# Rows of small tables found by two digits of the row number

### Which function is being tuned?

```python
e = jnp.stack([tbl_f[ids[:, f]] for f in range(16)], axis=1)        # (1024, 16, 16)
A = jnp.repeat(x0, 16, axis=1)                                      # x0: (1024, 39, 16)
Bm = jnp.repeat(e, 39, axis=2).reshape(1024, 16 * 39, 16)
z = jnp.einsum('bnh,bnd,nk,khd,kd->bkh', A, Bm, alpha, w, hv[..., 0])
h = jnp.concatenate([z.reshape(1024, 256), dense_ctx], axis=1)
h = jnp.maximum(h @ W_top1 + b_top1, 0.0)                           # 272 x 512
h = jnp.maximum(h @ W_top2 + b_top2, 0.0)                           # 512 x 256
y = h @ W_top3
```

### What was edited?

The row number of a small table is split in two digits: its place in a block of 125 rows, and the number of the block. VectorE works out the first digit at the start for all samples. One one-hot is made for each table (not for each slot) and each half of the samples, by VectorE straight from PSUM for the first half and by ScalarE for the second. TensorE multiplies it with all blocks of its table at once, tile by tile, for three tables at a time (a part), so that 8 or 10 candidate rows stand side by side in PSUM. VectorE then chooses: it compares the distance of the row number from each block's middle with half a block, multiplies the candidates by that, and sums over the blocks (`choose`). A window now waits for the choices of its own tile. The tiles run in natural order, with one lookup in each of the steps that LOOK_UP names, and the loads of x0 and the steps of the last tile are ordered anew. The coefficients are computed for each half of the output partitions with half the columns, and copied in two parts instead of five. The diff is cut to its core; removed lines that stand in the printed kernel are mostly left out.

```diff
-    ACT_SLOTS = (6, 10)
-    AHEAD = 6
-    ORDER = [(0, 0), (0, 1), (0, 2), (1, 0), (1, 1), (1, 2), (0, 3), (1, 3), (0, 4), (1, 4)]
-    ORDER += [(t, g) for t in range(2, T) for g in range(G)]
+    def parts_needed(g):
+
+        return max([of_small.index(f) // PART + 1 for h in range(g + 1) for f in fields_of(h) if f in of_small])
+
+    assert (NS, G) == (6, 5) and all(gathered(g) for g in range(G)) and MOST * D <= 4 * P
+
+    ORDER = [(t, g) for t in range(T) for g in range(G)]
     AT_STEP = {step: k for k, step in enumerate(ORDER)}
-
-    def act_slots(half):
-        return range(AT[NS] - ACT_SLOTS[half], AT[NS])
+    LOOK_UP = {(1, 1): (2, 0), (1, 4): (2, 1), (2, 1): (3, 0), (2, 4): (3, 1), (3, 1): (4, 0), (3, 2): (4, 1),
+               (3, 4): (5, 0), (4, 1): (5, 1), (4, 2): (6, 0), (4, 4): (6, 1), (5, 1): (7, 0), (5, 4): (7, 1)}
...
-        tab3 = sb("tab3", [LP, SLOTS, 3, D], BF16)
-        ids_rows16 = sb("ids_rows16", [NS, B], F16)
-        pick_sb = sb("pick_sb", [NS, NS], F16)
-        ids_bc = sb("ids_bc", [LP, NS, B], F16)
-        distance = sb("distance", [LP, HB], F16)
-        onehot = sb("onehot", [LP, SLOTS, HB], BF16)
+        tab3 = sb("tab3", [LP, 3, SLOTS, D], BF16)
+        rows_in = sb("rows_in", [NS * T, P], I32)
+        quotient = sb("quotient", [NS * T, P])
+        rows16 = sb("rows16", [NS * T, P], F16)
+        pick_sb = sb("pick_sb", [NS * T, NS * T], F16)
+        distance = sb("distance", [LP, NS, HB], F16)
+        onehot = sb("onehot", [LP, NS, B], BF16)
+        apart = sb("apart", [P, T, SLOTS])
+        apart_sq = sb("apart_sq", [P, T, SLOTS])
+        chosen = sb("chosen", [P, MOST, D])
...
             load_x0(0, range(GA), s_xa)
+            load_x0(0, range(GA, G), s_xb)
             load_x0(1, range(GA), s_xa)
-            load_x0(0, range(GA, G), s_xb)
-            load_x0(1, range(GA, G), s_xb)
...
+            def spread_rows(n, half):
+
+                if half and n < 2:
+                    pe.wait_ge(oh_ready, 3 if n == 0 else 2)
+                elif half:
+                    pe.wait_ge(distance_ready, n - 1)
                 for c in range(T2):
-                    for j in range(AT[n], AT[n + 1]):
-                        last = nc.tensor.matmul(oh_bank[:, c, :, :], onehot[:, j, c * P:(c + 1) * P],
-                                                tab3[:, j, :, :], start=(j == AT[n]), stop=(j == AT[n + 1] - 1))
-                last.then_inc(oh_done, 1)
+                    row = n * T + half * T2 + c
+                    last = nc.tensor.matmul(bc_bank(n, half)[0:LP, c, :],
+                                            pick_sb[:, row:row + 1].broadcast_to([NS * T, LP]), rows16[:],
+                                            start=True, stop=True)
+                last.then_inc(bc_done, 1)
+
+            def look_up(t, part):
+
+                if t < T2:
+                    pe.wait_ge(oh_ready, PARTS[part].stop)
+                else:
+                    pe.wait_ge(act_oh_ready, PARTS[part].stop)
+                pe.wait_ge(tab_ready, part + 1)
+                if 2 * t + part >= 1:
+                    pe.wait_ge(chosen_ready, 2 * t + part)
+                for n in PARTS[part]:
+                    for s in range(3):
+                        last = nc.tensor.matmul(rows_of(n), onehot[:, n, t * P:(t + 1) * P],
+                                                tab3[:, s, AT[n]:AT[n + 1], :], start=(s == 0), stop=(s == 2))
+                last.then_inc(lk_done, 1)
...
-                                                wbd[:, n % 2, :, :], start=(n == 0), stop=(n == 3),
-                                                skip_group_check=True)
-                last.then_inc(coef_done, 1)
+                                                wbd[:, n % 2].rearrange("p (c h) k -> p h c k", h=2)[:, h],
+                                                start=(n == 0), stop=(n == 3), skip_group_check=True)
+                if g in (0, G - 1):
+                    last.then_inc(coef_done, 1)
...
+            for t in range(1, T - 1):
+                for g in range(G if t < T - 2 else GA):
+                    z_sum(t, g)
+                    window(*ORDER[AT_STEP[t, g] + 2])
                     if g == 0:
+                        layer1(t - 1, 0)
+                        if t >= 2:
+                            layer3(t - 2)
                     elif g == 1:
+                        layer1(t - 1, 1)
                     elif g == 2:
+                        if t == 1:
+                            pe.wait_ge(s_w2, 16)
+                            pe.wait_ge(s_w3, 32)
+                        layer2(t - 1, 0)
                     elif g == 3:
+                        layer2(t - 1, 1)
                     else:
+                        dense1(t)
+                    if (t, g) in LOOK_UP:
+                        look_up(*LOOK_UP[t, g])
+            t = T - 1
+            z_sum(t - 1, 3)
+            z_sum(t - 1, 4)
+            layer2(t - 2, 1)
+            dense1(t - 1)
+            layer1(t - 1, 0)
+            window(t, 0)
+            layer1(t - 1, 1)
+            window(t, 1)
+            layer3(t - 2)
+            z_sum(t, 0)
+            layer2(t - 1, 0)
+            window(t, 2)
+            z_sum(t, 1)
+            layer2(t - 1, 1)
+            dense1(t)
+            window(t, 3)
+            z_sum(t, 2)
+            window(t, 4)
+            layer3(t - 1)
+            z_sum(t, 3)
+            z_sum(t, 4)
...
+            def make_onehot(n):
+                dve.wait_ge(bc_done, n + 1)
+                nc.vector.tensor_scalar(onehot[:, n, 0:HB], flat(bc_bank(n, 0)[0:LP]), own_row[0:LP], None,
+                                        ALU.is_equal).then_inc(oh_ready, 1)
...
+            def blocks():
+
+                dve.wait_ge(s_small_ids, 16)
+                for n, width, count in ((0, 10, 1), (1, 8, 3), (4, 10, 2)):
+                    assert all(small[m][1] == width for m in range(n, n + count))
+                    run = slice(AT[n], AT[n + count])
+                    nc.vector.tensor_tensor(
+                        apart[:, :, run].rearrange("p t (n j) -> p t n j", j=width),
+                        ids_small_sb[:, :, n:n + count].unsqueeze(3).broadcast_to([P, T, count, width]),
+                        middle[:, run].rearrange("p (n j) -> p n j", j=width).unsqueeze(1)
+                        .broadcast_to([P, T, count, width]), ALU.subtract).then_inc(apart_ready, 1)
+                dve.wait_ge(apart_ready, 3)
+                nc.vector.tensor_tensor(apart_sq[:], apart[:], apart[:], ALU.mult).then_inc(block_ready, 1)
+
+            def choose(t, part):
+
+                dve.wait_ge(lk_done, 2 * t + part + 1)
+                if 2 * t + part >= 1:
+                    dve.wait_ge(e_taken, 2 * (2 * t + part))
+                if (t, part) == (0, 0):
+                    dve.wait_ge(block_ready, 1)
+                own = slots_of(part)
+                count = own.stop - own.start
+                nc.vector.scalar_tensor_tensor(
+                    out=chosen[:, 0:count, :], in0=apart_sq[:, t, own].unsqueeze(2).broadcast_to([P, count, D]),
+                    scalar=0.25 * LP * LP, in1=flat(lk[:])[:, 0:count * D].rearrange("p (s d) -> p s d", d=D),
+                    op0=ALU.is_lt, op1=ALU.mult).then_inc(chosen_ready, 1)
+                e_t = e_sb[:, t, 0:Q].rearrange("p (f d) -> p f d", d=D)
+                dve.wait_ge(chosen_ready, 2 * t + part + 1)
+                for fields in ([slice(0, 1), slice(1, 3)] if part == 0 else [slice(3, 4), slice(4, 6)]):
+                    own_f = of_small[fields]
+                    step = own_f[-1] - own_f[0] if len(own_f) > 1 else 1
+                    width = small[fields.start][1]
+                    first = AT[fields.start] - own.start
+                    nc.vector.tensor_reduce(e_t[:, own_f[0]:own_f[-1] + 1:step, :],
+                                            chosen[:, first:first + width * len(own_f), :]
+                                            .rearrange("p (n j) d -> p n d j", j=width),
+                                            AX.X, ALU.add).then_inc(e_taken, 1)
...
+            nc.vector.tensor_scalar(quotient[:], rows_in[:], 0.5 * (LP - 1), 1.0 / LP, ALU.subtract,
+                                    ALU.mult).then_inc(rows_ready, 1)
+            dve.wait_ge(rows_ready, 1)
+            nc.vector.tensor_scalar(quotient[:], quotient[:], ROUND, ROUND, ALU.add,
+                                    ALU.subtract).then_inc(rows_ready, 1)
+            dve.wait_ge(rows_ready, 2)
+            nc.vector.scalar_tensor_tensor(out=rows16[:], in0=quotient[:], scalar=-float(LP), in1=rows_in[:],
+                                           op0=ALU.mult, op1=ALU.add).then_inc(rows_ready, 1)
...
+            choose(0, 0)
             product(0, 0)
+            choose(0, 1)
             product(0, 1)
+            choose(1, 0)
             product(0, 2)
+            product(0, 3)
+            product(0, 4)
```

(202 more changed lines are left out.)

258 lines of the change are left out of this document (56 added, 202 removed).

### What does the profiler show before the change?

How to read it: one execution, slowest core, us unless ns; L and a number is a source line. 1 busy time by engine, 2 the same in 40 slices (tenths; PEclk the granted TensorE clock), 3 DMA queues, 4 the chain that set the end, 5 groups by cost and what they waited for, 6 DMA issues and landing times.

```text
span 121.3 us, 3776 instructions
## 1 busy us (share of the span) xinstructions
PE 107.8 (89%) x1563; PEld 80.7 (67%) x1563; DVE 84.3 (69%) x158; ACT 59.1 (49%) x150; POOL 77.2 (64%) x85
## 2 busy tenths in 40 slices
PE   6999988589878999998659979999999999989992
PEld 2344455456556578797448959788787787778881
DVE  0599618799995999837977798595775776245321
ACT  1659709298822253469998771322522532322230
POOL 1877777677777767777677776767777676300000
PEclk9999999999999999999995899999999999999999
DMA  3999999994958599781920493849989610000000
GB/s 55 305 384 393 396 399 386 244 168 91 405 111 326 166 319 374 212 336 9 319 46 5 80 403 93 329 92 392 377 246 398 267 19 6 5 8 0 0 0 1
DMA packets 7641, 24.76 MB, mean 204 GB/s; under 512 B 2306, under 2 KB 4738, under 8 KB 5576
## 3 DMA queue, kind: packets, MB, share of 16 engines
q1 hardware_dynamic: 4752, 23.33, 54.0%
q0 software_dynamic: 2560, 0.66, 4.8%
q10 hardware_dynamic: 312, 0.53, 1.5%
HBM read 24.51 MB, written 0.00 MB: 202 GB/s over the span
## 4 chain that ended last, share of the span: by engine, by line
PE 52%; ACT 10%; issue 3%; DVE 3%; DVEq 0%; ACTq 0%
PE hp L364 13%; PE zp L331 13%; PE hp L390 11%; ACT distance L674 5%; PE win L325 4%; PE lk L300 3%; PE hp L359 3%; DVE x_sb L573 3%; ACT onehot L678 3%; PE hp L427 2%; ACT e_both L701 1%; PE hp L331 1%; PE lk L331 1%; PE zp L390 1%; ACT h_sb L716 1%
## 5 line engine op out<-in xcount | busy, mean ns | idle before, releaser
L270 POOL DMA_INDIRECT e_sb<-in_tbl,ids_sb x80 | 76.8, 960 | 26.3 <-issue 24.1
L573 DVE TENSOR_TENSOR x_sb<-x_rep,win 128x1024 f32<-128x1024 f32 (+1 forms) x41 | 48.1, 1187 | 13.3 <-PE win L325 11.7
L550 DVE TENSOR_SCALAR onehot<-ids_bc,params_sb 125x512 bf16<-125x512 f16 x92 | 28.7, 376 | 0.0
L331 PE MATMUL zp<-x_sb,coef 128*32 128x128 f32 x520 | 21.8, 283 | 1.2 <-DVE x_sb L573 1.0
L364 PE MATMUL hp<-z_sb,w_sb 128*128 128x128 f32 x128 | 19.1, 296 | 0.3 <-ACT z_sb L708 0.3
L716 ACT ACTIVATE h_sb<-hp,params_sb 128x128 f32<-128x128 f32 x30 | 9.4, 363 | 19.6 <-PE hp L364 19.6
L364 PEld LDWEIGHTS hp<-z_sb,w_sb 128*128 128x128 f32 x128 | 16.3, 200 | 3.0 <-issue 2.4
L325 PE MATMUL win<-ident,e_both 128*128 128x128 f32 x40 | 12.0, 303 | 6.7 <-ACT e_both L701 6.5
L701 ACT COPY e_both<-e_sb 128x128 f32<-128x128 f32 x40 | 11.3, 295 | 12.2 <-DVE e_sb L559 10.6
L390 PE MATMUL hp<-h_sb,w_sb 128*128 128x128 f32 x120 | 17.1, 286 | 0.1
L331 PEld LDWEIGHTS zp<-x_sb,coef 128*32 128x32 f32 x520 | 12.3, 110 | 5.8 <-issue 2.4
(11 more groups left out here) (42 smaller groups left out, 63.5 us busy)
## 6 DMA issues: line engine op xcount, KB each, us to landing
x_rep<-in_r_x_a SPq DMA_DIRECT2D x8, 1536.0 KB
x_rep<-in_r_x_b SPq DMA_DIRECT2D x8, 1024.0 KB
e_sb<-in_tbl,ids_sb POOLq DMA_INDIRECT x80, 2.8
alpha_sb<-in_alpha SPq DMA_DIRECT2D x1, 768.0 KB, 7.0
w_sb<-in_w_top_z SPq DMA_DIRECT2D x1, 512.0 KB, 18.3
w_sb<-in_w_top SPq DMA_DIRECT2D x1, 512.0 KB
x_sb<-in_tab_small ACTq DMA_DIRECT2D x1, 432.0 KB, 3.4
alpha_sb<-in_alpha SPq DMA_DIRECT2D x1, 192.0 KB, 4.2
```

What stands on the lines that cost most here:

```text
L270: pool.indirect_dma_start(e_sb[:, t, f * D:(f + 1) * D], None, tables[f], bass.IndirectOffsetOnAxis(ids_sb[:, t, f:f + 1], 0))\
L331: last = nc.tensor.matmul(z_part(t, zh)[32 * c:32 * c + 32], coef[:, g, 4 * zh + c, :, :].rearrange("p h k -> p (h k)"), x_sb[:, AT_STEP[t ...
L550: last = nc.vector.tensor_scalar(onehot[:, j, :], ids_bc[:, n, half * HB:(half + 1) * HB], slot_row[0:LP, j:j + 1], None, ALU.is_equal)
L573: nc.vector.tensor_tensor(x_sb[:, k % G, pairs.start:pairs.stop, :], x_rep[:, t % 2, g, pairs.start:pairs.stop, :], win[k % 3][:, 0, :].un ...
```

### How long did it take before?

| what | value |
|---|---|
| median of three timed executions | 124.17 us (124.02 to 128.3) |
| profiled execution, its own time | 123.07 us |
| its span in the trace | 121.3 us |
| TensorE busy | 107.8 us (89%), 1563 matmuls |
| VectorE busy | 84.3 us (69%), 158 instructions |
| ScalarE busy | 59.1 us (49%) |
| GpSimd busy | 77.2 us (64%) |
| granted TensorE clock, mean over the span | 0.986 |
| window copy on ScalarE, transposition on TensorE, mean of one | 0.295 us, 0.303 us |

### Faster or slower?

Faster: a run takes 3.1% less time than it did.

The changed kernel takes 120.31 us (median of four timed executions, 119.64 to 120.88), the kernel before 125.07 us beside it. The ratio is 0.969, with a 95% interval of 0.962 to 0.975: faster by 3.1%. The profiled execution took 120.74 us, its span is 118.9 us.

What follows compares the result with a forecast made beforehand. The 80 gathers were taken to bound the changed kernel: 107.5 us at their end, then 8.2 us perhaps less 0.5, and 0.7 queued work, span near 116, plus 2.9 to the timed median: 118.8 us, range 116.5 to 122.5.

Steps and rivals of the forecast that it cites:

- the gathers set the pace: From tile 3 or 4 on, gathers of tile t landing near 3.2 + 12.5(t + 1) + 2.8 us make TensorE wait.
- the end is that of the gathers: At the kernel's end: last landing 105.9 us, then window copy and transposition, half a product and semaphores, giving 107.5 us.
- the first product: At the start: the first product should begin near 17.5 instead of 22.2 us.
- the first half held by VectorE: Up to the fourth tile of the kernel before: VectorE makes 92 one-hots in 28.7 us between products of 1.19 us.
- the work queued behind the windows: Near the end, after the last gather: work queued behind the windows was to cost about 0.7 us.
- the span of 116: Whole changed kernel: the span from start to end was put near 116 us.
- The 2.8 us of the prediction: For each gather, including the last: the data was to land some 2.8 us after its issue.
- 2.9 us between span and time: On top of the span near 116 us: 2.9 us added to reach the timed median of 118.8 us.
- A choice with its two sums: New work on VectorE: 16 choices and their sums at an estimated 1.2 us, with five products 8.5 us a tile.
- Tile 1: Early in the changed kernel: tile 1 was to start near 27.5 us.
- TensorE alone: Without waits for gathers: TensorE at 10 us a tile would end near 105 us.
- The rival: Tiles 4 to 7: waits at gathers lower TensorE's clock, 13.4 us a tile, time 127 us; chance of slower 0.07.

### Why was the prediction nearly right?

**The main cause.** The kernel before was held by TensorE, which came late to its steady pace because one-hots had to be made for every slot first; the changed kernel is held by the 80 gathers, for which the kernel before had waited 0.8 us in all. Two results show it. With 16 of the 80 gathers left out, the changed kernel took 111.7 instead of 120.3 us, while the kernel before gained only 2% by the same cut. And in the kernel before, making one one-hot for each table instead of one for each slot gave 0.6% with all gathers (not distinguishable from nothing) and, together with the 16 gathers left out, 7.2%; in the traces 5.1 us of that come from the one-hots, and 2.9 us from a faster start of that one execution. The gain of 3.1% is what the kernel before had left between its own pace and that of the gathers.

**What held.** The prediction said that from tile 3 or 4 on the gathers set the pace and that the end is that of the gathers; window copies that had waited 0.8 us for gathers wait 29.8 us, and the chain of waits is made of gathers up to 89.5 us. It put the first product at 17.5 us, and it started at 17.9. It held the narrower coefficients and the new work on VectorE for affordable: with the coefficient matmuls run twice the time was 120.2 us, unchanged, and with 16 gathers left out the chain of waits from 40 to 99 us is TensorE's alone.

On the kernel before, the prediction named the wrong engine: it had the first half held by VectorE, which makes 92 one-hots in 28.7 us. ScalarE makes the other 16, each in two instructions, and these are the ones on the chain of waits, which the profile follows back to 36 us: 5.5 + 3.0 us between 53 and 71 us, of the kind

```profile
53.13 0.62 ACT distance L674
...
53.77 0.73 ACT onehot L678
```

while VectorE's are not on it. The runs cut both together, so that they don't tell the two apart.

**The term that was off: the work queued behind the windows.** The prediction let the last of the 80 gathers set the end: issued at 103.1, landed 2.8 us later, then 1.6 us for window, half a product and semaphores and 0.7 us for work queued behind the windows until the last sums over z. That gather landed as forecast, at 105.6 us, 2.3 us after its issue. But the last sums began at 110.78, 5.2 us later and not 2.3, and this makes up the 2.9 us between the span of 116 in the prediction and the measured 118.9. ScalarE and TensorE were still at earlier work, since the chain leaves the gathers eleven gathers before the last: at the one issued at 89.52 us, which landed after 5.78.

**Why that gather was late.** The 2.8 us of the prediction was the median of the kernel before, and it stands on 4 of 80 gathers. The change did not lengthen the landings: in the kernel before, the same gather of tile 6 took 6.49 us and the next one 6.36. It is the x0 traffic that does: with the x0 loads of tiles 2 to 7 left out, the median landing was 2.4 us. Then the end did hang on the last gather, as forecast, and the time was 119.0 us, with a granted clock of 0.53 for 3.4 us behind that gather.

The Trainium skill's page "DMA: Bandwidth & Descriptors" (section "Anatomy of one DMA") puts the fixed cost of a DMA issued from GpSimd at about 2.0 us; the 2.4 us measured without the x0 loads are near it, the 5.78 us beside them are not. Its page "Perfetto Trace Analysis" (section "DMA Instruction — SWDGE (GPSIMD)") says that such an instruction's end in the profile is the end of descriptor generation and not of the data's move; the traces agree, with 0.94 us for the instruction and 5.78 us until a window could be copied.

**Smaller errors that went the other way or nowhere.** The prediction added 2.9 us between span and time, by setting the span of one execution against the median of others; in the same execution it is 120.74 − 118.9 = 1.8 us, and the median lies 1.4 us over that span. By luck this hid half of the error of the span. A choice with its two sums was put at 1.2 us and takes 0.60 + 2 × 0.51 = 1.6; by the prediction's own figures two of them and five products make 8.35 us a tile, not 8.5. Tile 1 began its sums near 33 instead of 27.5 us, and TensorE alone, put near 105 us, ends at 110.4 with 16 gathers left out. None of this shows in the end, since the gathers were later still.

**The rival.** The prediction's way to a slower kernel was the lower clock behind each wait. The lower clock came, but early: from 10 to 20 us, in the start, the granted clock was 0.50, again from 28.3 to 31.6 us, and from 69.4 to 72.9 us it was 0.54, after TensorE had been busy for 5.95 of the 9 us before. Behind all three TensorE still had waits for gathers ahead, which took the loss up. The executions agree: of the changed kernel's four, the one with the lowest mean clock, 0.896, was the fastest, with 119.64 us. Where a wait of 2.4 us fell late, at 81.5 to 84 us in the kernel before with fewer one-hots, the loss stayed: work that takes 35.1 us at full clock took 38.3.

**What stays open.** In the kernel before with fewer one-hots TensorE reached tile 4 at 72.5 us, in the changed kernel at 67.3. Of those 5 us, 2.0 lie before the first sum of tile 0; how much of the rest belongs to the natural order and how much to the lookup tile by tile was not tried apart. Nor is it shown why the changed kernel keeps its late waits short (1.0 us and less after 85 us, against 2.42 us in the kernel before with fewer one-hots and 1.97 us with dummy matmuls added to that): from tile 2 on both take the tiles in the same order, and that the lookups for later tiles fill the time is an argument, not a measurement.

### What carries over to other kernels?

Before taking work from the engine that is busiest, look for the chain that waits for nobody (here 80 issues at 1.25 us, ending at 103 us of 121): it is the floor, and cutting it together with the suspected work shows what each is worth when neither cut alone does. Size such a floor with the landing time under the traffic of the stretch that counts (in the kernel before 6.4 us near 90 us and 2.4 near 103), not with a median over the whole span, and ask how many transfers the median stands on. And see whether the engine behind the chain can catch up with it before the end: here the last gather was not waited for, since TensorE was still 23 us of work behind an earlier one.

### What did the runs show of the hardware?

- GpSimd issued a gather every 1.25 us (0.94 us, and 0.30 us between two, in the median), from 3.1 to 103.2 us beside the x0 loads and from 3.2 to 103.4 us without those of tiles 2 to 7. The landing did depend on them: 2.4 us in the median without, 4.72 to 6.49 us for the gathers issued near 90 us in both kernels with them.
- In three traces a wait of about 2 us in otherwise full work was followed by the lower clock: 2.42 us before a stretch of 6.8 us at a mean clock of 0.52, 1.97 us before a sum that took 1.05 instead of 0.65 us, and 2.42 us, with the x0 loads left out, before 6.5 us at 0.50. Ten dummy matmuls in the place of the first wait kept the clock up. It is no rule: with the coefficient matmuls run twice, TensorE waited 2.05 and 1.95 us, and the clock stayed full.
- The granted clock differed from execution to execution of one kernel: its mean was 0.896 to 0.986 in the four of the changed kernel.
